# Attention and expert layer on eight cores: an earlier first normalisation, later last projections, and the last token tile finished on VectorE

### Which function is being tuned?

```python
x = L0_attn_query                       # (2, 2048, 128)
xn = _layernorm(x, axis=-1)
x = x + attn(xn) + ffn(xn)

# attn: 16 heads of width 8
q = split(query @ q_w.T + q_b) / scale
k = split(query @ k_w.T + k_b)
v = split(query @ v_w.T + v_b)
attn = softmax(einsum('bhqd,bhkd->bhqk', q, k))
out = merge(einsum('bhqk,bhkd->bhqd', attn, v)) @ out_w.T + out_b

# ffn: top 2 of 8 experts
scores = softmax(einsum('bsd,ed->bse', hidden_states, gate_w) + gate_b)
top_v, top_i = top_k(scores, 2)
val_sum = top_v.sum(axis=-1)
for e in range(8):
    gate = (top_i == e).sum(-1) * val_sum
    inter = x @ wi.T + bi + (x @ lora_A[e].T) @ lora_B[e].T
    out = out + gate[..., None] * (relu(inter) @ wo.T + bo)
```

### What does the change do?

DVE normalises group 0 before it takes the statistics of group 1, instead of after. The projection of `ctxA` for token tile 0 moves from step NSTEP - 3 to NSTEP - 5; those for tiles 2 and 3, until now around the last products, both come behind them, and the one filler product there is dropped. The two PSUM banks of the projections now hold tiles 0 and 1, and 2 and 3, and DVE adds `y_tok` to them in these halves (it was three tiles and one). For token tile 3 the scaled odd part and the final sum, an ACT instruction and a POOL addition until now, become one DVE instruction behind the four even parts; tiles 0 to 2 stay as they were.

```diff
--- before.py
+++ after.py
@@ -72,7 +72,7 @@
 WARM, WARM_AGAIN = 18, 3
 Y_STEP = 1
 TAIL = NSTEP - STEPS - LEAD + 2
-A_AT = {NSTEP - 3: (0, 1), NSTEP - 2: (1, 2)}
+A_AT = {NSTEP - 5: (0, 1), NSTEP - 2: (1, 2)}
 PV_LAG = 2
 NPB = 12
 PG = 4
@@ -215,7 +215,7 @@
         pads_set, projected, y_summed = sem("pads_set"), sem("projected"), sem("y_summed")
         last_saved, even_projected, odd_projected = (sem(n) for n in ("last_saved", "even_projected", "odd_projected"))
         r_ready, even_ready, odd_ready = (sem(n) for n in ("r_ready", "even_ready", "odd_ready"))
-        out_ready, out_stored = sem("out_ready"), sem("out_stored")
+        out_ready, last_out, out_stored = sem("out_ready"), sem("last_out"), sem("out_stored")
 
         ORDER = [(0, 0), (1, 0), (0, 1), (1, 1), (2, 0), (3, 0), (2, 1), (3, 1)]
 
@@ -474,7 +474,7 @@
                 if h % 2 and 3 <= h < H - 1:
                     sum_groups((h - 3) // 2)
 
-            for j in range(GT):
+            for j in range(GT - 1):
                 pool.wait_ge(even_ready, j + 1)
                 pool.wait_ge(odd_ready, j + 1)
                 pool.tensor_tensor(out_tok[:, j, :], even_part[:, j, :], odd_part[:, j, :], ALU.add).then_inc(out_ready, 1)
@@ -532,8 +532,8 @@
                 then(dve.tensor_reduce(wmax[:], eq[:], AX.X, ALU.max))
 
             statistics(0)
+            normalise(0)
             statistics(1)
-            normalise(0)
             statistics(2)
             normalise(1)
             statistics(3)
@@ -600,7 +600,7 @@
                 dve.tensor_scalar(ctxA[:, qs], ctxA[:, qs], vb, None, ALU.add).then_inc(ctxA_ready, 1)
 
             dve.wait_ge(y_done, 1)
-            for i, js in enumerate((slice(0, GT - 1), slice(GT - 1, GT))):
+            for i, js in enumerate(tiles):
                 dve.wait_ge(projected, js.stop)
                 dve.tensor_tensor(y_sum[:, js, :], out_bank[i][:, js, :], y_tok[:, js, :], ALU.add).then_inc(y_summed, 1)
 
@@ -608,9 +608,13 @@
                 dve.wait_ge(even_projected, j + 1)
                 dve.reciprocal(r_last[:, j, :], even_bank[j][:, D:D + 2]).then_inc(r_ready, 1)
                 dve.wait_ge(r_ready, j + 1)
-                dve.wait_ge(y_summed, 2 if j == GT - 1 else 1)
+                dve.wait_ge(y_summed, 2 * j // GT + 1)
                 dve.scalar_tensor_tensor(out=even_part[:, j, :], in0=even_bank[j][:, 0:D], scalar=r_last[:, j, 0:1],
                                          in1=y_sum[:, j, :], op0=ALU.mult, op1=ALU.add).then_inc(even_ready, 1)
+            dve.wait_ge(even_ready, GT)
+            dve.wait_ge(odd_projected, GT)
+            dve.scalar_tensor_tensor(out=out_tok[:, GT - 1, :], in0=odd_bank[GT - 1], scalar=r_last[:, GT - 1, 1:2],
+                                     in1=even_part[:, GT - 1, :], op0=ALU.mult, op1=ALU.add).then_inc(last_out, 1)
 
         @block.scalar
         def _(act):
@@ -722,11 +726,12 @@
             act.wait_ge(sums_ready, NQ * (PAIRS - 2))
             for i in range(GT // NQ):
                 act.copy(acc[(PAIRS - 1) % 2][:, i * P:(i + 1) * P], psO[:, i * P:(i + 1) * P]).then_inc(last_saved, 1)
-            for j in range(GT):
+            for j in range(GT - 1):
                 act.wait_ge(odd_projected, j + 1)
                 act.wait_ge(r_ready, j + 1)
                 act.activation(odd_part[:, j, :], odd_bank[j], ACT.Identity, scale=r_last[:, j, 1:2]).then_inc(odd_ready, 1)
-            act.wait_ge(out_ready, GT)
+            act.wait_ge(out_ready, GT - 1)
+            act.wait_ge(last_out, 1)
             act.dma_start(io["out"][:, tiles[1], :], out_tok[:, tiles[1], :]).then_inc(out_stored, 16)
 
         @block.tensor
@@ -918,7 +923,7 @@
 
                 for j in range(a, b):
                     pe.wait_ge(ctxA_ready, 2 * j // GT + 1)
-                    pe.matmul(out_bank[j // (GT - 1)][:, j, :], ctxA[:, j * P:(j + 1) * P], out_w, start=True, stop=True).then_inc(projected, 1)
+                    pe.matmul(out_bank[2 * j // GT][:, j, :], ctxA[:, j * P:(j + 1) * P], out_w, start=True, stop=True).then_inc(projected, 1)
 
             for t in range(NSTEP):
                 h, s = divmod(t, STEPS)
@@ -937,10 +942,8 @@
                 if t in A_AT:
                     project_pairs(*A_AT[t])
             products(NSTEP - 2)
-            project_pairs(2, 3)
             products(NSTEP - 1)
-            project_pairs(3, GT)
-            warm(psM[:, 1, 1, :], 1)
+            project_pairs(2, GT)
             pe.wait_ge(loaded["w_end"], 16)
             for j in range(GT):
                 if j % NQ == 0:
```

### What did one profiled run look like?

The page is one execution under the profiler, slowest core; times in us unless marked ns, Lnnn a source line. Parts: engine busy times, 40 slices in busy tenths (PEclk is TensorE's granted clock), DMA queues, the critical chain, the costliest instruction groups (busy, mean ns, idle before and its releaser), DMA issues.

```text
span 199.1 us, 4873 instructions; the slowest of 8 cores (197.4 to 199.1 us)
## 1 busy us (share of the span) xinstructions
PE 189.9 (95%) x1760; PEld 75.7 (38%) x1761; DVE 172.9 (87%) x222; ACT 162.9 (82%) x325; POOL 88.0 (44%) x231
## 2 busy tenths in 40 slices
PE   6998989999999999999999999999999999999991
PEld 6864733355332333333333333332333333332361
DVE  4687689989899999999999999999999999955422
ACT  4177633347899999999999999999999999999962
POOL 1650294886625283438235532734283346322003
PEclk9999999999999999999999999999999999999998
DMA  5853459970050304224140000000000000000001
GB/s 118 172 194 64 117 145 300 280 178 29 1 122 25 95 12 126 78 47 104 34 119 5 13 5 2 1 18 3 3 10 9 2 1 16 1 0 18 2 3 53
DMA packets 12780, 12.56 MB, mean 63 GB/s; under 512 B 2484, under 2 KB 11668, under 8 KB 12756
## 3 DMA queue, kind: packets, MB, share of 16 engines
q1 hardware_dynamic: 11588, 12.01, 23.1%
q0 software_dynamic: 1024, 0.11, 0.4%
q10 hardware_dynamic: 144, 0.13, 0.2%
HBM read 7.29 MB, written 4.19 MB: 58 GB/s over the span
## 4 chain that ended last, share of the span: by engine, by line
PE 82%; SPq 3%; DVE 3%; DMA 3%; POOL 3%; ACT 2%; issue 2%; POOLq 0%; DVEq 0%; ACTq 0%
PE psO L913 35%; PE psM L837 19%; PE psE L893 15%; PE psO L778 3%; SPq L298 2%; DVE pmax L573 2%; PE psE L862 2%; PE psO L869 2%; ACT probs L714 1%; DMA kM<-k_slots 1%; DMA qM<-m_rows 1%; PE psM L761 1%; PE psM L921 1%; PE psE L743 1%; PE psM L893 1%
## 5 line engine op out<-in xcount | busy, mean ns | idle before, releaser
L573 DVE TENSOR_REDUCE pmax<-psM 128x1 f32<-128x1024 f32 x128 | 147.1, 1216 | 3.5 <-PE psM L837 3.0
L714 ACT ACTIVATE probs<-psE 128x512 f32<-128x512 f32 x244 | 130.2, 601 | 6.2 <-PE psE L893 3.3
L913 PE MATMUL psO<-probs,v_aug 128*30 128x256 f32 x1024 | 81.2, 390 | 0.7 <-ACT x L705 0.3
L893 PE MATMUL psE<-qM,kM 51*128 51x512 bf16 x244 | 51.2, 379 | 0.5 <-ACT probs L714 0.3
L837 PE MATMUL psM<-kM,qM 48*128 48x512 bf16 x256 | 49.2, 386 | 1.0 <-DMA kM<-k_slots 0.5
L449 POOL DMA_DIRECT2D qM<-m_rows x32 | 18.7, 585 | 45.5 <-ACT m_rows L684 45.5
L913 PEld LDWEIGHTS psO<-probs,v_aug 128*30 128x30 f32 x1024 | 20.2, 106 | 35.3 <-issue 26.9
L837 PEld LDWEIGHTS psM<-kM,qM 48*128 48x128 bf16 x256 | 12.3, 92 | 49.7 <-issue 41.2
L893 PEld LDWEIGHTS psE<-qM,kM 51*128 51x128 bf16 x244 | 21.6, 94 | 14.9 <-ACT probs L714 8.5
L411 POOL TENSOR_SCALAR rowmax<-pmax 128x1 f32<-128x1 f32 x64 | 17.4, 278 | 21.4 <-DVE pmax L573 20.4
L441 POOL TENSOR_TENSOR sums<-x 30x256 f32<-30x256 f32 x12 | 8.7, 726 | 0.9
(11 more groups left out here) (126 smaller groups left out, 150.1 us busy)
## 6 DMA issues: line engine op xcount, KB each, us to landing
kM<-k_slots SPq DMA_DIRECT2D x32, 96.0 KB, 2.8
qM<-q_slots SPq DMA_DIRECT2D x16, 96.0 KB, 2.8
k_slots<-parts SPq DMA_DIRECT2D x4, 336.0 KB, 3.5
x<-in_x SPq DMA_DIRECT2D x4, 256.0 KB, 5.1
k_slots<-parts SPq DMA_DIRECT2D x4, 224.0 KB, 3.5
w_ffn<-in_w_ffn SPq DMA_DIRECT2D x1, 834.0 KB, 9.9
qM<-m_rows POOLq DMA_DIRECT2D x32, 3.0 KB, 1.7
k_slots<-parts SPq DMA_DIRECT2D x4, 112.0 KB, 4.3
```

The lines of the kernel that those rows point to most:

```text
L573: dve.tensor_reduce(pmax[:, h % 2, qt, c:c + 1], psM[:, m % 2, :, :], AX.XY, ALU.max).then_inc(m_done, 1)
L714: act.activation(probs[:, n % NPB, :], ring(n), ACT.Exp).then_inc(exp_done, 1)
L893: pe.matmul(ring(n), kM[rows, h, s * P:(s + 1) * P], qM[rows, h, :], start=True, stop=True).then_inc(scores_ready, 1)
L913: mm = pe.matmul(tiled(psO[32 * g:32 * g + VROWS, 0:HQ]), v_aug[:, key_tile(s, half), h // 2, w0:w0 + VROWS], share(probs[:, (2 * u + half ...
```

### How fast was the old version?

| what | value |
|---|---|
| time, median of 3 runs (lowest to highest) | 201.91 us (201.41 to 202.75) |
| profiled execution: time, span of the slowest core | 200.87 us, 199.1 us |
| spans of the eight cores | 197.4 to 199.1 us |
| PE busy | 189.9 us (95%) |
| DVE busy | 172.9 us (87%) |
| ACT busy | 162.9 us (82%) |
| POOL busy | 88.0 us (44%) |

### Faster or slower?

About level: a run takes 0.28% less time than it did.

| | before | after |
|---|---|---|
| time, median of 22 runs each | 201.65 us | 200.97 us |
| ratio after to before, 95% interval | | 0.9972 (0.9960 to 0.9985) |
| profiled execution: time, span of the slowest core | 200.87 us, 199.1 us | 200.89 us, 199.0 us |
| PE, DVE, ACT, POOL busy (slowest core) | 189.9, 172.9, 162.9, 88.0 us | 188.7, 173.4, 162.9, 87.5 us |

The ratio is a gain of 0.56 us (0.30 to 0.81, the interval times 201.65). It is taken from the fast runs of both kernels, set against each other, and is not the quotient of the two medians, which differ by 0.68 us. The two profiled executions hardly differ, since each shows one execution and its slowest core; the spans of the cores reached 197.6 to 199.0 us after.

What follows compares the result with a forecast made beforehand. The prediction took the kernel as bound by its matrix engine almost everywhere (PE busy 189.9 of 199.1 us). Its gains, 0.25 + 0.05 + 0.3 = 0.6 us, led to a forecast of 201.3 us, range 200.6 to 202.1.

Steps and rivals of the forecast that it cites:

- The last tile: At the very end, VectorE's own instruction ends near 195.85 us instead of GpSimd's fourth addition at 196.12: 0.3 us won.
- The start: First group normalised from about 6.3 us, its transpositions ending near 8.9; 0.25 us let through to the end.
- The projections: In the tail, last products start perhaps 0.15 us earlier, the wider sum takes some 0.1 longer; VectorE's chain keeps about 0.05.
- The way to a slower end that was feared: Later second statistics delay the second normalisation, the wider sum delays all four output tiles, products wait for ScalarE: 202.4 us.

### Why the total of the prediction was right, and two of its terms were not

The forecast was a gain of 0.6 us, from three terms, and 0.56 us (0.30 to 0.81) was measured. The main cause is the tail: **with the last token tile on VectorE, GpSimd has three additions to make instead of four, and the span ends 2.94 us behind GpSimd's last instruction, because GpSimd's closing DRAIN is the last to end.** GpSimd's end stood 4.40 us behind the last exponential's before and stands 3.85 behind it now, 0.55 us less, as much as the whole measured gain. 0.46 of it is one addition (four took 1.83 us, three take 1.37), 0.09 the earlier last products.

- **The last tile, forecast 0.3 us: right direction, mis-sized, 0.46.** The step that failed is its end point. The forecast set DVE's last instruction (195.85) against GpSimd's fourth addition (196.12) and took the issue of the last store for what the end hangs on. By that rule the tail would have won 0.31 us (4.43 less 4.12 from the last exponential to ACT's store). But in all eight kernels that were run the end kept its 2.94 us from GpSimd's last instruction and not from the store: GpSimd's DRAIN outlasted the wait for the stores in all of them, by 0.7 us before the change and by 0.4 to 0.5 us after. An addition on GpSimd that nothing waited for, put back into the changed kernel, left the stores where they were and moved the end of the span by 0.42 us; the kernel took 201.51 us, 0.9998 (0.9975 to 1.0020) of the time before. With the last tile alone changed, the ratio was 0.9984 (0.9966 to 1.0002).
- **The start, forecast 0.25 us through to the end: not borne out.** The change of the first normalisation alone measured 1.0007 (0.9990 to 1.0023): nothing that can be seen, 0.2 us at most. Its first half came true: the first group's normalisation starts at 6.47 us instead of 7.84, the fillers hold PE until they end, and the copy of the transposed group starts 1.0 us earlier. That is more than the 0.3 us forecast for PE. Half of it is the edit: with the first normalisation alone moved the copy starts 0.5 us earlier, as the four transpositions take 0.60 us where the forecast had 0.76. The rest goes with the fillers, which took 5.62 to 7.19 us from core to core, whatever the kernel. The step that failed is how that gain gets to the long middle. The forecast had the first stored cut queue behind the fourth normalisation and that one unmoved, which leaves nothing but the 0.21 us that the cut had waited for PE; it let 0.25 us through all the same. And the later normalisations did move. The second one still starts at the same place (6.45 us behind the first statistics, 6.50 before), but it now waits for its inverse deviation and runs beside GpSimd's memsets, in 1.43 us instead of 1.08. The third starts 0.3 us later, the fourth ends 0.3 us later, and the first stored cut queues behind it. The gain that PE had in hand is spent on a wait of DVE's own order. No run moved the memsets alone, but the length follows their overlap: 1.08 us on all cores of the kernels without the edit, where they fall on the statistics, and with the edit 1.43 to 1.44 us on the 27 cores with the full overlap, 1.08 us on the one with none. The Trainium skill, "SBUF — State Buffer" (SBUF: two separate sides), says that VectorE in a 2-port mode and GpSimd share a pair of ports as an exclusive lock; the rows agree with a conflict, 1.43 against 1.08 us, and no run here shows which port it is.
- **The projections, forecast 0.05 us: right, 0.09.** The last products start 0.12 us nearer to the last exponential, the wider second sum of VectorE takes 0.42 us instead of 0.29 and gives back 0.05. Alone it can't be told in the time: 1.0006 (0.9985 to 1.0027).
- **The way to a slower end that was feared** was half real: the later second statistics did delay VectorE's chain, by 0.3 us, but PE's earlier start hid it: the third cut, of group 1, starts at 16.88 us instead of 17.25. The wider sum cost 0.05.

So 0.25 + 0.05 + 0.3 was in truth about 0 to 0.2, 0.09 and 0.46. The total came out because a term that was too large stood beside one that was too small. How much of the measured 0.56 us is the start's stays open between 0 and 0.2: the whole change without it measured 0.9982 (0.9964 to 0.9999), the whole change 0.9972 (0.9960 to 0.9985).

That the end is GpSimd's could have been read in the kernel before: the rows of its closing have GpSimd's DRAIN from 195.6 us on for 3.19 us, to 198.8, and SyncE, with both stores landed, through at 198.1. Why that DRAIN takes 3.19 us where VectorE's takes 0.39 and ScalarE's 0.15 no run shows. The Trainium skill, "Runtime: NRT & Kernel Launch" (the preamble/postamble breakdown), has a barrier behind the kernel that waits for all engines to be done; the traces show a wait of the same kind inside the span, at the program's own closing, and that it is GpSimd it waits for: an instruction that nothing else waited for moved the end by 0.42 us.

### What carries over to other kernels?

At the end of a kernel, look at the closing DRAIN of each engine and not only at the last store or the last instruction: taking one 0.46 us instruction off GpSimd won 0.46 us, though the store it fed went out only 0.2 us earlier and VectorE then finished 0.18 us behind GpSimd. This was seen with ACT's store issued from 0.16 us ahead of GpSimd's end to 0.34 us behind it; a store 0.4 to 0.5 us later than in the changed kernel should take over the end (an estimate from how much earlier SyncE was through than GpSimd's DRAIN), which was not tried. A step on the path to the first stores has to be followed through the engine that issues it in order; PE half a microsecond early was worth 0.2 us at most here, as the next instruction stands behind four normalisations of another engine. And a part whose gain is a tenth of a microsecond is read from stretches between two events of one core, where the medians repeat to 0.01 us, not from times that spread by a microsecond.

### What did the runs show of the hardware that was not expected?

- The end of a core's span followed the end of GpSimd's last instruction by 2.94 us on all 64 cores of the eight kernels, 2.71 us of it to the end of GpSimd's closing DRAIN, and an unused 0.45 us addition moved it by 0.42 us, with the stores unchanged. VectorE's DRAIN took 0.39 us, ScalarE's 0.11 to 0.15.
- The same normalisation of four tiles on VectorE took 1.08 us, 1.43 us with 0.84 us of GpSimd's memsets beside it, and 1.15 to 1.19 us with about 0.5 us of them.
